# One-hot row blocks of histogram chunks two to four made by GpSimd

## What was changed

GpSimd builds `hot_win` of chunks two to four (n = 1, 2, 3), once the histogram before has ended; VectorE builds `hot_win` of the first chunk and all of `hot_row`. TensorE, and ScalarE where it reuses the memory of the inputs, wait on a new semaphore too.

```diff
@@ gpsimd, behind the diag operations
+            g.wait_ge(s["hotr"], 1)
+            for n in range(1, NHIST):
+                g.wait_ge(s["hist"], n)
+                wins = win_b[:, n * HCH:(n + 1) * HCH].rearrange("p (b j) -> p b j", j=RUN)
+                for w in range(NW):
+                    last = g.tensor_scalar(hot_win[:, :, w, :], wins, float(w), None, ALU.is_equal)
+                last.then_inc(s["hotw"], 1)
@@ scalar
             a.wait_ge(s["hotr"], NHIST)
+            a.wait_ge(s["hotw"], NHIST - 1)
@@ tensor
             def histogram(n):
                 t.wait_ge(s["hotr"], n + 1)
+                if n:
+                    t.wait_ge(s["hotw"], n)
@@ vector, histogram(n)
-                for w in range(NW):
-                    nc.vector.tensor_scalar(hot_win[:, :, w, :], wins, float(w), None, ALU.is_equal)
+                if n == 0:
+                    for w in range(NW):
+                        nc.vector.tensor_scalar(hot_win[:, :, w, :], wins, float(w), None, ALU.is_equal)
                 for r in range(P):
```

More of the change, by code:

```diff
@@ L248, in gps_layer @@
         coef = spent[:, 10 * NW:11 * NW]
-        names = ("edges wload wmain const const2 wtp wev hotr hist stats normd rowsh wss wsc diag nwt bn bna bg1 kps cntp chain "
+        names = ("edges wload wmain const const2 wtp wev hotr hotw hist stats normd rowsh wss wsc diag nwt bn bna bg1 kps cntp chain "
                  "counted tabs final issued outs xn tp hid main hgv gtp ghT gps gate hev split xstore "
```

## What the kernel has to compute

```python
def _L0_gnn_ref(x, W, bias, rows, cols):          # rows = src, cols = dst
    h = x @ W.T + bias
    deg = segment_sum(ones(rows.shape), rows, num_segments=n)
    norm = rsqrt(1.0 + deg)[:, None]
    h = norm * h
    agg = segment_sum(h[cols], rows, num_segments=n)
    return norm * (agg + h)

xn = _layernorm(x)
x = x + _L0_gnn_ref(xn, W, bias, src, dst) + _L0_mix_ref(xn)   # linear attention with a gate
x = x + _L0_ffn_ref(_layernorm(x))                             # MLP on the upper half of the nodes by a score
```

## The kernel as it stood

| | us |
|---|---|
| time, median of 3 runs | 1412.29 |
| span of the profiled execution | 1997.4 |
| VectorE busy, 47 to 222 us | 165.2 of 175 |
| TensorE busy, 47 to 222 us | 140.4 of 175 |
| GpSimd busy, 47 to 222 us | 2.1 of 175 |
| GpSimd, 782 indirect gathers of the last stage, in the profiled execution | 750.8 |

### Its profile

The page is one execution under the profiler, slowest core; times in us unless marked ns, Lnnn a source line. Parts: engine busy times, 40 slices in busy tenths (PEclk is TensorE's granted clock), DMA queues, the critical chain, the costliest instruction groups (busy, mean ns, idle before and its releaser), DMA issues.

```text
span 1997.4 us, 30287 instructions
## 1 busy us (share of the span) xinstructions
PE 1217.1 (61%) x6477; PEld 921.7 (46%) x6478; DVE 999.2 (50%) x3592; ACT 371.1 (19%) x1168; POOL 799.8 (40%) x851
## 2 busy tenths in 40 slices
PE   2689799746655566566554555665556466445672
PEld 2588678534443444444443434443344344333452
DVE  8999899235343443443433434343343333333457
ACT  7545565310110101101101011010110101010110
POOL 0000152535444454455454535535454453534510
PEclk9799999877877787787777777877778787767896
DMA  7003133322222222222222212222222222222204
GB/s 182 1 2 105 34 98 90 116 71 77 82 71 66 79 84 74 73 79 81 72 71 71 80 57 76 83 67 79 66 81 65 76 76 60 79 68 74 84 27 128
DMA packets 89628, 150.13 MB, mean 75 GB/s; under 512 B 31231, under 2 KB 61663, under 8 KB 88955
## 3 DMA queue, kind: packets, MB, share of 16 engines
q0 software_dynamic: 37536, 102.55, 17.8%
q1 hardware_dynamic: 30438, 25.96, 4.8%
q10 hardware_dynamic: 21606, 21.05, 3.6%
HBM read 132.83 MB, written 12.80 MB: 73 GB/s over the span
## 4 chain that ended last, share of the span: by engine, by line
another core or an unknown queue 32%; issue 23%; PE 21%; DVE 13%; SPq 4%; ACT 4%; ACTq 1%; DMA 1%; DVEq 1%; POOL 0%
PE bank L875 7%; PE bank L820 3%; DVE big_t L988 3%; PE bank L758 2%; SPq L371 2%; PE bank L750 2%; ACT keyB L611 2%; PE bank L742 1%; PE bank L843 1%; DVE gath L983 1%; PE bank L647 1%; DVE big_g L1461 1%; PE bank L865 1%; DVE keyB L1033 1%
## 5 line engine op out<-in xcount | busy, mean ns | idle before, releaser
L441 POOL DMA_INDIRECT gath<-table,idx_stage x782 | 750.8, 960 | 829.9 <-SPq L373 510.5
L875 PE MATMUL bank<-w_sb,keyB 128*125 128x256 f32 x800 | 281.3, 527 | 335.5 <-ACT keyB L611 335.5
L1268 DVE TENSOR_SCALAR onehot<-iota_b,row_of,minus_row 128x128 bf16 x916 | 255.2, 319 | 448.7 <-issue 281.1
L875 PEld LDWEIGHTS bank<-w_sb,keyB 128*125 128x125 f32 x800 | 213.1, 274 | 409.9 <-ACT keyB L611 361.9
L820 PE MATMUL bank<-gath,onehot 128*128 x916 | 259.8, 404 | 181.4 <-remote 80.6
L865 PE MATMUL bank<-vv,w_sb 128*128 128x125 f32 x1600 | 224.5, 294 | 114.8 <-issue 113.7
L865 PEld LDWEIGHTS bank<-vv,w_sb 128*128 128x128 f32 x1600 | 211.4, 211 | 107.4 <-issue 105.4
L820 PEld LDWEIGHTS bank<-gath,onehot 128*128 x916 | 89.1, 97 | 342.2 <-issue 258.9
L611 ACT ACTIVATE keyB<-bank,b_sb 128x125 f32<-128x125 f32 x400 | 108.3, 381 | 644.9 <-remote 605.7
L1298 DVE SCALAR_TENSOR_TENSOR WT<-bank,norm,WT 125x256 f32<-125x256 f32 x50 | 24.2, 484 | 332.2 <-ACT WT L619 149.4
L619 ACT ACTIVATE WT<-bank,norm 125x256 f32<-125x256 f32 x50 | 23.8, 475 | 747.3 <-issue 383.4
(11 more groups left out here) (294 smaller groups left out, 1517.7 us busy)
## 6 DMA issues: line engine op xcount, KB each, us to landing
gath<-table,idx_stage POOLq DMA_INDIRECT x782
onehot<-in_x ACTq DMA_DIRECT2D x50, 125.0 KB
parts<-table ACTq DMA_DIRECT2D x50, 125.0 KB
h_s<-in_x ACTq DMA_DIRECT2D x50, 125.0 KB
big_g<-in_x SPq DMA_DIRECT2D x5, 1120.0 KB
table<-parts SPq DMA_DIRECT2D x50, 112.0 KB
out<-big_g SPq DMA_DIRECT2D x8, 560.0 KB
w_sb<-in_L_ffn_w SPq DMA_DIRECT2D x2, 1024.0 KB
```

The source lines that it names most:

```text
L441: g.indirect_dma_start(out=gath[:, j, :], out_offset=None, in_=table[:, :], in_offset=bass.IndirectOffsetOnAxis(ap=idx_stage[:, j:j + 1], ...
L875: last = t.matmul(bank[7][0:P, 0:C], hid[:, k, :], w2_sb[:, k, :], start=k == 0, stop=k == HC - 1)
L1268: last = nc.vector.tensor_scalar(onehot_g[:, slots, u * 128:(u + 1) * 128].rearrange("p a r -> p (a r)"), iota_b[:, :], row_of[:, bass.ds( ...
```

## Measured

The edit cost 3.1% of the run time.

The kernel after takes 1458.82 us (median of 4 runs, 1454.18 to 1460.04), the kernel before on the same chip 1412.04 us (1411.67 to 1413.61): a ratio of 1.031 (95% interval 1.0292 to 1.0327), 46.8 us slower. Its profiled execution has a span of 1458.1 us; that of the kernel before is 1997.4 us long, so the two are compared only up to the last histogram, where 31 undisturbed one-hot operations take 3.85 us in the kernel before and 3.84 us in changed kernels.

The account below looks back on a forecast made before the run. The prediction took VectorE to bound the first 222 us, and GpSimd's chunks alternating with histograms to delay the last histogram by 28 us: 1412 + 28 = 1440 us, between 1406 and 1478.

Parts of the forecast that it names:

- the wait orders the time: Histograms of chunks two to four: GpSimd and TensorE alternate through the one buffer; last histogram ends near 184 instead of 156 us.
- it reaches the end one for one: After the last histogram: its 28 us delay goes on to the TensorE-bound stage and to the kernel's end.
- GpSimd's price per operation: Row-block operations on GpSimd: about 0.97 us beside one-hot operations, 0.55 beside sorting, 0.4 with VectorE idle.
- The forecast chunks: GpSimd's row blocks of chunks two to four: at those prices they end near 82, 127 and 174 us.
- What sharing costs VectorE: VectorE beside GpSimd's 150 operations: slowed by at least 22 us, more than is saved.
- The other side: GpSimd keeps 0.4 us an operation, 20 us a chunk, hidden by row operations: 1400 us; chance of faster 0.13.
- the 19 us: VectorE's row blocks of chunks two to four: moving them takes at most 19.0 us off that engine.
- the wait for key products: VectorE's column maxima come sooner than TensorE's key products after the previous histogram, so part of the saving comes back.

## Review

### Why the direction was right and the size short

**The main cause.** The change put GpSimd into a serial chain with TensorE: one buffer of row blocks, so GpSimd starts a chunk when a histogram ends, and the next histogram starts when the chunk is done. A chunk takes GpSimd about 40 us where VectorE needed 6.1 to 6.7. TensorE waited 48.3 us for the three chunks, the last histogram ended 44.1 us later, and the kernel became 46.8 us slower (1412.0 to 1458.8). With the same GpSimd operations running but nobody waiting for them, the kernel took 1425.2 us, 11.1 us above the kernel before: the wait is worth about 36 of the 46.8 us. The other 11.1 us are what sharing costs, 15.9 us, less the 4.7 us by which the kernel became faster when nobody built the three blocks.

**That the wait orders the time, and that it reaches the end one for one: right.** The prediction let the last histogram end 28 us late and carried the 28 us to the end. It ended 44.1 us late, and the end moved 46.8. In three further kernels the two moved together within 1.3 us. The last 2.7 us lie behind the last histogram. From its end to the end of the profiled execution the four changed kernels took 1254.4, 1256.2, 1258.0 and 1258.2 us, the kernel after being the third, so 2.7 us are within what this stretch varies; no run was made for them.

**GpSimd's price per operation: the step that was mis-sized.** The prediction put 0.97 us beside one-hot operations, 0.55 beside sorting and 0.4 with VectorE idle, from operations of other kinds on 128 elements. The trace of the kernel after has one every 0.75 to 0.85 us beside one-hot operations, every 0.70 to 1.07 beside the exchanges of the sort, and every 0.70 to 0.77 with VectorE idle. So the first price was somewhat too high, and the other two were too low, the idle one by about 0.3 us. That one does not follow from its source either: the 0.31 us for 128 elements would scale to 0.48, they are a type conversion, and VectorE ran two short operations (0.19 and 0.15 us) beside it, so it was not alone. Two errors of opposite sign partly cancelled. The forecast chunks were 33, 35 and 37 us, the measured ones 40.1, 38.6 and 40.7: 14.4 us in sum, nearly all of the 16 us by which the last histogram came later than forecast (200 against 184). The Trainium skill, "GPSIMD Engine Reference", section 3.1, measures GpSimd at about 2.6 cycles an element for a two-input operation; at its 1.2 GHz that would be an estimated 0.43 us for 200 elements. The operation here has one input, and the 0.68 us of this trace decide: over half as much again.

**What sharing costs VectorE: right in size, not on the path in the kernel after.** At least 22 us were forecast for 150 operations; the rows lost 17.7 us and the exchanges 3.7, 21.4 in all. But VectorE then idled 39.0 us for key products, so its loss was hidden behind the wait. Where nobody waits for GpSimd it shows: with all of GpSimd's operations kept 1425.2 us, without them 1409.3, a distance of 15.9 us. The Trainium skill, "SBUF — State Buffer", section "Who interferes with whom", says that a VectorE instruction with two SBUF inputs contends with a GpSimd instruction that reads SBUF, and that one in a 2-port mode contends with GpSimd. The trace agrees for the exchanges (two inputs), which became longer. The one-hot operations (one input) became longer too; that they run in a 2-port mode no run here shows.

**The other side, a cheap GpSimd that leaves about 12 of the 19 us as a gain: wrong.** With the row blocks built by nobody at all, the kernel took 1409.3 us, 4.7 us less than the kernel before (ratio 0.9963, 0.9949 to 0.9977). VectorE waited 6.2 us for ScalarE's statistics and, in six waits, 11.7 us for key products, where before it had waited 4.8 us for histograms. The prediction named the wait for key products but gave it too little, and did not see the one for ScalarE. Even a GpSimd that cost nothing could not have won 12 us.

**A forecast of ours that missed.** With 20 of the 50 operations of a chunk given to GpSimd, the chunk was expected to be done in 16 us and the wait to vanish (1415 us). The kernel took 1426.8: in one chunk four GpSimd operations lasted 4.3 to 4.4 us each, through four runs of VectorE's one-hot operations, the 20 operations took 32.5 us instead of 16.0, and TensorE waited 10.7 us.

### What to carry to other kernels

Before work goes to an idle engine, draw the chain through the shared buffer: if the new maker may start only when the consumer is done, and the consumer waits for it, the maker's whole time beyond what it hides is paid at every round, however idle the engine was. Price the operation on that engine with nobody beside it, and with the neighbour that it will have; here guesses scaled from other kinds of operation were too high beside VectorE's one-hot operations (0.97 us against 0.75 to 0.85) and short by about 40% with VectorE idle (0.4 against 0.68). Taking work off a busy engine gains only what the next wait on it lets through: of the 19 us that were taken off VectorE, 4.7 reached the time of the kernel when nobody did the work.

### What the runs showed of the hardware

A one-hot operation of 200 bf16 elements per partition takes GpSimd 0.68 to 0.71 us with VectorE idle, and VectorE 0.123 us (6.14 us for 50): a factor of 5.5 or more.

The two engines share in two ways that we had not told apart. In most stretches they alternate: one GpSimd operation every 0.85 us, and 42 VectorE operations in 7.1 to 7.2 us instead of 5.2. In others VectorE takes all: in the kernel with 20 operations a chunk on GpSimd, a GpSimd operation lasts 4.27 to 4.41 us, through 31 VectorE operations that run at their undisturbed 3.84 us, until an operation of another kind comes; in another chunk one lasts 5.5 us. That kernel showed both, for the same pair of operations. The kernel with all 50 on GpSimd has a milder form beside the exchanges of the sort: in one stretch GpSimd starts one every 0.70 us and an exchange takes 0.64 to 0.75 us, in another GpSimd needs about 1.0 us and an exchange takes 0.54 to 0.59 us, against 0.56 undisturbed. What decides between the ways stays open, no run here was made for it. The Trainium skill, "SBUF — State Buffer", section "Who interferes with whom", says that against a VectorE operation in a 2-port mode whoever issues first has the shared pair for the whole instruction while the other fully blocks. Neither way fits that as it stands: in the first, VectorE starts about five operations within one GpSimd operation of 0.78 us, and in the second the block lasted over a whole run of instructions.

The kernel with twenty operations a chunk on GpSimd spread over 10.2 us from run to run (1419.0 to 1429.2), the kernel before over 2.6. That the two ways of sharing make the spread is a guess: one of its executions was profiled.
